# Cross-attention and butterfly feed-forward: q in three stacks, the up table and weights first, low parts on GpSimd

**Trace summary.** The page is one execution under the profiler, slowest core; times in us unless marked ns, Lnnn a source line. Parts: engine busy times, 40 slices in busy tenths (PEclk is TensorE's granted clock), DMA queues, the critical chain, the costliest instruction groups (busy, mean ns, idle before and its releaser), DMA issues.

```text
span 209.3 us, 4722 instructions
## 1 busy us (share of the span) xinstructions
PE 183.0 (87%) x1842; PEld 139.2 (66%) x1842; DVE 138.1 (66%) x316; ACT 121.6 (58%) x246; POOL 119.2 (57%) x96
## 2 busy tenths in 40 slices
PE   0899696799299999999959999878899999999995
PEld 0586373467157767768638677555678697889994
DVE  5683787385138878679648779786688989553111
ACT  1345533676516785865845875858869379991000
POOL 0127390099936999999969989995000190028000
PEclk9999999999759999999999999999999999999999
DMA  6849999999702906909917209000000000000111
GB/s 177 253 109 236 382 240 309 152 233 233 166 4 76 206 6 152 317 17 226 130 62 188 44 18 210 2 3 5 0 5 2 0 3 0 0 0 28 50 50 50
DMA packets 13314, 22.74 MB, mean 109 GB/s; under 512 B 2178, under 2 KB 10500, under 8 KB 12996
## 3 DMA queue, kind: packets, MB, share of 16 engines
q1 hardware_dynamic: 12048, 21.27, 41.8%
q10 hardware_dynamic: 1236, 1.10, 2.1%
HBM read 8.87 MB, written 0.92 MB: 47 GB/s over the span
## 4 chain that ended last, share of the span: by engine, by line
PE 57%; DMA 14%; DVE 11%; ACT 7%; issue 4%; POOL 3%; SPq 2%; DVEq 0%; ACTq 0%; POOLq 0%
PE psum L300 11%; PE psum L594 9%; PE psum L578 8%; PE psum L310 7%; DMA cd_sb<-in_cd 7%; PE psum L351 5%; PE psum L338 5%; PE psum L321 5%; DMA kst<-k_part 4%; ACT qst L669 3%; DVE negmax L865 3%; DMA ctx_sb<-in_ctx 2%; ACT probs L729 2%; PE psum L465 2%; DVE x1T L1141 1%
## 5 line engine op out<-in xcount | busy, mean ns | idle before, releaser
L865 DVE TENSOR_REDUCE negmax<-psum 112x2 f32<-112x750 f32 x64 | 57.2, 928 | 18.0 <-PE psum L321 17.9
L729 ACT ACTIVATE probs<-psum 128x448 f32<-128x448 f32 (+1 forms) x84 | 42.8, 543 | 12.9 <-PE psum L338 11.1
L321 PE MATMUL psum<-kst,qst 96*112 96x375 bf16 x128 | 30.8, 332 | 9.2 <-DMA kst<-k_part 4.5
L300 PE MATMUL psum<-ctx_sb,wk_sb 96*128 96x375 f32 (+1 forms) x64 | 26.8, 549 | 8.7 <-DMA ctx_sb<-in_ctx 6.0
L338 PEld LDWEIGHTS psum<-qst,kst 112*128 112x128 bf16 x384 | 23.3, 98 | 16.1 <-issue 5.7
L338 PE MATMUL psum<-qst,kst 112*128 112x112 bf16 x384 | 31.6, 214 | 2.6 <-ACT probs L729 1.4
L351 PE MATMUL psum<-probs,v_sb 128*17 128x113 f32 (+1 forms) x768 | 24.7, 262 | 0.2 <-DVE o_p L946 0.2
L321 PEld LDWEIGHTS psum<-kst,qst 96*112 96x112 bf16 x128 | 13.6, 132 | 16.0 <-DMA kst<-k_part 4.7
L310 PE MATMUL psum<-wv_sb,ctx_sb 96*128 96x256 f32 (+3 forms) x96 | 23.3, 380 | 0.1
L300 PEld LDWEIGHTS psum<-ctx_sb,wk_sb 96*128 96x128 f32 (+1 forms) x64 | 12.6, 215 | 15.7 <-issue 9.8
L578 PE MATMUL psum<-x1T,wup 128*128 128x384 f32 (+1 forms) x96 | 21.3, 373 | 0.5 <-DVE x1T L1141 0.4
(11 more groups left out here) (115 smaller groups left out, 314.0 us busy)
## 6 DMA issues: line engine op xcount, KB each, us to landing
kst<-k_part SPq DMA_DIRECT2D x42, 192.0 KB, 3.6
ctx_sb<-in_ctx SPq DMA_DIRECT2D x8, 281.2 KB, 7.7
qst<-q_all SPq DMA_DIRECT2D x6, 336.0 KB, 11.4
kst<-u_sb SPq DMA_DIRECT2D x6, 192.0 KB, 8.9
wexp_sb<-in_wexp SPq DMA_DIRECT2D x1, 1028.0 KB, 10.6
wcon_sb<-in_wcon SPq DMA_DIRECT2D x1, 1024.0 KB, 11.8
table<-in_fu SPq DMA_DIRECT2D x1, 1016.0 KB, 7.4
table<-in_fd SPq DMA_DIRECT2D x1, 1016.0 KB, 6.1
```

Of the source, the lines that this page charges most:

```text
L300: last = mm(psum[:, bank, 0:NKV], wk_sb[0:k, kc, mg, :], ctx_sb[b % 3][0:k, kc, :], start=(kc == 0), stop=(kc == 1))
L321: last = mm(psum[0:NQ, MAXB[p % 2] + m, 0:NKV], queries(b)[0:SROW, h, :], kst[0:SROW, b % 3, h, 0:NKV], start=True, stop=True)
L729: af(probs[0:m, s % 6, :, 0:NQ], block_of_scores(s)[0:m], ACT.Exp).then_inc(S["exp_done"], 1)
L865: dve.tensor_reduce(negmax[:, 2 * p:2 * p + 2, 0], psum[0:NQ, bank:bank + 2, 0:NKV], AX.X, ALU.max, negate=True).then_inc(S["s_done"], 1)
```

**Starting point.**

- measured, median of 3 (lowest, highest): 214.96 us (211.95, 215.21)
- the profiled execution, its span: 211.15 us, 209.3 us
- mean granted TensorE clock: 0.982
- PE busy: 183.0 us (87%)
- PE weight load busy: 139.2 us (66%)
- DVE busy: 138.1 us (66%)
- ACT busy: 121.6 us (58%)
- POOL busy: 119.2 us (57%)
- TensorE idle 40.06 to 54.00 us (step 0), 54 to 58 us: 0.7 us, 4.0 us

**Task.**

```python
# x (8, 112, 256), ctx (8, 375, 192), 16 heads of 16, all float32
q = split_heads(layernorm(x) @ Wq + bq)
k, v = split_heads(ctx @ Wk + bk), split_heads(ctx @ Wv + bv)
attn = softmax(clip(q @ k.T * 0.25, -1e4, 1e4))   # 1/375 everywhere if any is NaN
x = x + merge_heads(attn @ v) @ Wo + bo
h = layernorm(x) @ W_exp + b_exp                  # 256 -> 1024
h = butterfly(h, up_weights)                      # 10 stages: pairs at distance 1, 2, ..., 512
h = gelu(h + up_bias)                             # exact
h = butterfly(h, down_weights)
out = x + h @ W_con + b_con + down_bias
```

**Modification.** q gets a third stack (batches 0-1, 2-4, 5-7), the last of which is sent in step 1. The 1 MB table of the up weights is loaded right behind the first loads; the factors of the upper up stages follow W_exp, and W_con with its factors goes behind the second stack of q. The parts of k of batch 1 move from the memory of the up weights to that of the exponentials, whose constant column is set later. The low parts of k of batch 1 and of the last two groups of q go from VectorE to GpSimd, with the remainders in SBUF instead of PSUM. GpSimd builds the block of the up weights first, then the selector rows; its upper stages take the up weights first and W_con second. The last four products of the up weights move into step 0, behind its first scores. The small loads of step 3 are spread over steps 3, 4 and 5.

```diff
-Q_STACKS = [(0, 2), (2, 6)]
+Q_STACKS = Q_TOKENS
...
-        k_part1 = [u_place[:, i * KP:(i + 1) * KP].bitcast(BF16).rearrange("p (m t) -> p m t", m=2) for i in range(3)]
+        k_part1 = [first[0][:, i * KP:(i + 1) * KP].bitcast(BF16).rearrange("p (m t) -> p m t", m=2) for i in range(3)]
         probs = first[0][:, :].rearrange("p (s h t) -> p s h t", s=6, h=GH)
...
+        def rest_of_q(n):
+
+            mg, k = n % 2, Q_TOKENS[n // 2][1]
+            return (psum[:, RINGB[mg], :] if n < 4 else q32[:, mg, :])[:, 0:k * NQ]
...
             load_ctx(1)
+            sp.dma_start(table[:, 0:TW], fu).then_inc(S["up_in"], 16)
...
             stack_q(sp, 0, 2)
-            sp.dma_start(table[:, 0:TW], fu).then_inc(S["up_in"], 16)
             sp.dma_start(wexp_sb[:, :, :], wexp).then_inc(S["wexp_in"], 16)
+            sp.dma_start(cu_sb[:, :, :, :, :], cu).then_inc(S["cu_in"], 16)
...
             load_ctx(2)
-            sp.dma_start(wcon_sb[:, :, :], wcon).then_inc(S["wcon_in"], 16)
-            sp.dma_start(cd_sb[:, :, :, :, :], cd).then_inc(S["wcon_in"], 16)
+            sp.wait_ge(S["ql_done"], 4)
+            for part in range(3):
+                stack_q(sp, 1, part)
             sp.wait_ge(S["sel_done"], 2)
             for slot in (1, 2):
                 sp.dma_start(kst[SROW:KROWS, slot, :, :], kst[SROW:KROWS, 0, :, :]).then_inc(S["sel_in"], 16)
-            sp.wait_ge(S["ql_done"], 6)
-            for part in range(3):
-                stack_q(sp, 1, part)
+            sp.dma_start(wcon_sb[:, :, :], wcon).then_inc(S["wcon_in"], 16)
+            sp.dma_start(cd_sb[:, :, :, :, :], cd).then_inc(S["wcon_in"], 16)
...
-                if b == 0:
-                    sp.dma_start(cu_sb[:, :, :, :, :], cu).then_inc(S["cu_in"], 16)
+                if b == 1:
+                    sp.wait_ge(S["ql_done"], 6)
+                    for part in range(3):
+                        stack_q(sp, 2, part)
...
                 if b == 3:
                     sp.dma_start(bo_sb[:, :], bo.partition_broadcast(P)).then_inc(S["misc_in"], 16)
+                    sp.dma_start(upb_sb[:, :], upb).then_inc(S["misc_in"], 16)
+                if b == 4:
                     sp.dma_start(bcon_sb[:, :], bcon.partition_broadcast(P)).then_inc(S["misc_in"], 16)
                     sp.dma_start(db_sb[:, :], dbias.partition_broadcast(P)).then_inc(S["misc_in"], 16)
-                    sp.dma_start(upb_sb[:, :], upb).then_inc(S["misc_in"], 16)
+                if b == 5:
                     sp.dma_start(wo_sb[:, :, :], wo).then_inc(S["misc_in"], 16)
...
# TensorE, before step 0
-            pe.wait_ge(S["kl_done"], 3)
+            pe.wait_ge(S["k_done"], 3)
             project_v(1, (0, 1), JB)
...
             score_pair(0, 5)
-            score_pair(0, 6)
             pe.wait_ge(S["wexp_in"], 16)
             pe.wait_ge(S["low_up"], LOW - 1)
-            pe.wait_ge(S["ql_done"], 5)
+            pe.wait_ge(S["qr_done"], 5)
             low_up(0)
+            score_pair(0, 6)
+            pe.wait_ge(S["qr_done"], 6)
+            low_up(1)
             score_pair(0, 7)
-            pe.wait_ge(S["ql_done"], 6)
-            for j in range(1, 4):
-                low_up(j)
+            low_up(2)
+            low_up(3)
             transpose_maxima(0)
-            for j in range(4, J):
-                low_up(j)
-            pe.wait_ge(S["u_done"], J)
-            pe.wait_ge(S["sel_done"], 2)
...
# TensorE, step(b)
                 pair(0)
                 pair(1)
+                if b == 0:
+                    for j in range(4, J):
+                        low_up(j)
...
                 pe.wait_ge(S["row_done"], 2 * b + 1)
+                if b == 0:
+                    pe.wait_ge(S["u_done"], J)
+                    pe.wait_ge(S["sel_done"], 2)
                 scores_t(b, 0)
...
# ScalarE
-            act.wait_ge(kst_in[1], SLOTS * landed(1))
             for j in range(4):
                 keep_up(j)
             row_of_maxima(0, 0)
             keep_up(4)
+            row_of_maxima(0, 1)
             keep_up(5)
-            row_of_maxima(0, 1)
...
# VectorE
-            k_low(2, JB)
-            k_low(3, OB)
...
-            q_low(4)
...
-            q_low(5)
...
             find_largest(0)
+            dve.wait_ge(kst_in[1], SLOTS * landed(1))
+            dve.memset(probs[:, :, :, NQ:QW], 1.0 / NKV).then_inc(S["mean_col"], 1)
...
# GpSimd
             pool.wait_ge(S["ln_done"], TILES)
+            pool.wait_ge(S["up_in"], 16)
+            low_stages(False, "low_up")
+            k_low(2)
+            k_low(3)
             pool.wait_ge(S["identb_in"], 16)
+            pool.wait_ge(S["kl_done"], 4)
             selectors(0)
             pool.wait_ge(S["sel_done"], 1)
+            q_low(4)
+            pool.wait_ge(S["ql_done"], 5)
             selectors(1)
             pool.wait_ge(S["sel_done"], 2)
-            pool.wait_ge(S["up_in"], 16)
-            low_stages(False, "low_up")
+            q_low(5)
             pool.wait_ge(S["low_up"], LOW - 1)
-            pool.wait_ge(S["wcon_in"], 32)
+            pool.wait_ge(S["cu_in"], 16)
+            pool.wait_ge(S["u_done"], J)
             pool.wait_ge(S["q_ready"], 6)
             pool.wait_ge(S["xt_ready"], 4)
-            high_stage(wcon_sb[:, :, :], C, cd_sb, True, 2, early=4, late=5)
-            high_stage(wcon_sb[:, :, :], C, cd_sb, True, 1, early=6, late=7)
-            high_stage(wcon_sb[:, :, :], C, cd_sb, True, 0, early=8, late=9)
-            pool.wait_ge(S["cu_in"], 16)
-            pool.wait_ge(S["u_done"], J)
-            high_stage(u_sb[:, :, :], C + 1, cu_sb, False, 0, early=10, late=11)
-            high_stage(u_sb[:, :, :], C + 1, cu_sb, False, 1, early=12, late=13)
-            high_stage(u_sb[:, :, :], C + 1, cu_sb, False, 2, early=14, late=15)
+            high_stage(u_sb[:, :, :], C + 1, cu_sb, False, 0, early=4, late=5)
+            high_stage(u_sb[:, :, :], C + 1, cu_sb, False, 1, early=6, late=7)
+            high_stage(u_sb[:, :, :], C + 1, cu_sb, False, 2, early=8, late=9)
+            pool.wait_ge(S["wcon_in"], 32)
+            high_stage(wcon_sb[:, :, :], C, cd_sb, True, 2, early=10, late=11)
+            high_stage(wcon_sb[:, :, :], C, cd_sb, True, 1, early=12, late=13)
+            high_stage(wcon_sb[:, :, :], C, cd_sb, True, 0, early=14, late=15)
```

More of the change, by code:

```diff
@@ L151, in program @@
             dve_set sel_done sel_in ln_stats ln_rstd ln_done xt_ready xt_done q_ready qh_done qr_done qm_done ql_done
-            q_in0 q_in1 kst_in0 kst_in1 kst_in2
+            q_in0 q_in1 q_in2 mean_col kst_in0 kst_in1 kst_in2
             low_up low_dn u_ready u_done up_high down_high pool_step
@@ L161, in program @@
         ctx_in = [S["ctx_in0"], S["ctx_in1"], S["ctx_in2"]]
-        q_in = [S["q_in0"], S["q_in1"]]
+        q_in = [S["q_in0"], S["q_in1"], S["q_in2"]]
         kst_in = [S["kst_in0"], S["kst_in1"], S["kst_in2"]]
@@ L171, in parts_of_k, with parts_of_q @@
             return k_part1 if b == 1 else k_part
-        def parts_of_q(part, b, k):
-            n = int(b >= Q_STACKS[1][0])
+        def parts_of_q(part, n):
             first, many = Q_STACKS[n]
-            return q_place[part][:, 2 * NQ * first:2 * NQ * (first + many)].rearrange("p (m t) -> p m t", m=2)[
-                :, :, NQ * (b - first):NQ * (b - first + k)]
+            return q_place[part][:, 2 * NQ * first:2 * NQ * (first + many)].rearrange("p (m t) -> p m t", m=2)
         def queries(b):
-            n = int(b >= Q_STACKS[1][0])
-            first = Q_STACKS[n][0]
-            return q_stacks[n][:, :, NQ * (b - first):NQ * (b - first + 1)]
+            n = max(i for i, (first, _) in enumerate(Q_STACKS) if first <= b)
+            t = NQ * (b - Q_STACKS[n][0])
+            return q_stacks[n][:, :, t:t + NQ]
+        def rest_of_q(n):
+            mg, k = n % 2, Q_TOKENS[n // 2][1]
+            return (psum[:, RINGB[mg], :] if n < 4 else q32[:, mg, :])[:, 0:k * NQ]
         def stack_q(queue, n, part):
@@ L190, in stack_q @@
                     queue.dma_start(q_stacks[n][s:SROW:SLOTS, :, :],
-                                    parts_of_q(part, *Q_STACKS[n])).then_inc(q_in[n], 16)
+                                    parts_of_q(part, n)[:, :, :]).then_inc(q_in[n], 16)
         def token_bank(t):
@@ L345, in times_v @@
                     pe.wait_ge(S["o_step"], 4 * b - 2)
+                if g == 0 and not b:
+                    pe.wait_ge(S["mean_col"], 1)
                 for c in range(3):
@@ L424, in _ @@
             score_pair(0, 4)
-            pe.wait_ge(S["kl_done"], 4)
+            pe.wait_ge(S["k_done"], 4)
             project_v(1, (2,), OB)
             score_pair(0, 5)
-            score_pair(0, 6)
             pe.wait_ge(S["wexp_in"], 16)
             pe.wait_ge(S["low_up"], LOW - 1)
-            pe.wait_ge(S["ql_done"], 5)
+            pe.wait_ge(S["qr_done"], 5)
             low_up(0)
+            score_pair(0, 6)
+            pe.wait_ge(S["qr_done"], 6)
+            low_up(1)
```

(68 more changed lines are left out.)

**Effect.** Run time went down by 5.0%.

The changed kernel takes 202.84 us (median of 10, 202.38 to 204.46) against 215.2 us (211.95 to 216.47) before: a ratio of 0.950, 95% interval 0.945 to 0.955. The profiled execution took 203.95 us, its span is 202.1 us. The execution of before that was profiled is one of the shortest of its kernel (211.15 us), so the two spans differ by 7.2 us and the medians by 12.4 us; executions of some kernels here differ by 3 to 4.5 us, and ranges stand beside medians for that reason. The ratios go by the faster executions of each kernel alone, so that 0.950 is not 202.84 / 215.2.

The account below looks back on a forecast made before the run. Bound by TensorE's ordered stream of batch steps, about 14 us each; 6.5 us (step 1, containing step 0's gain) + 2 us (step 4) = 8.5 us of 214.96, so 206.5 us predicted, 202 to 211.3 in 8 of 10 cases.

Parts of the forecast that it names:

- The gain in total: forecast 8.5 us: Whole kernel: 6.5 us from step 1 and 2 us from step 4, of 214.96 us, less a little for the table.
- Step 0 starting 2.5 to 3 us earlier: Before step 0: ScalarE's 2.99 us wait goes and low parts leave VectorE, so step 0 comes 2.5 to 3 us earlier.
- GpSimd's low parts of k coming 1.5 to 2 us earlier: Before step 1: GpSimd waits only for the copied up weights, so its low parts come 1.5 to 2 us earlier.
- Step 1 starting about 6.5 us earlier through a shorter queue: Batch 2's stacks land near 51.5 us instead of 57.95; step 1 starts about 6.5 us earlier, containing step 0's gain.
- one cause of the two given: Before step 1: earlier low parts from GpSimd, and a queue shorter by a third stack of q and the table.
- The stop in step 4, taken as 2.2 us: Step 4: VectorE stood 3.03 us while bias loads moved, TensorE lost about 2.2 us; spread loads bring back most.

**Why the prediction was right in sum, and which terms were wrong.**

**The main cause.** Two of the change's parts make the whole measured gain, and both take a stop of TensorE away. The kernel before with only a third stack of q (its last 1 MB sent in step 1) and with the small loads spread took 202.65 us; the whole change took 202.84 us, and the kernel before 215.2 us. The trace of the kernel before near its median (214.65 us) has both stops: step 1 took 20.13 us and step 4 took 19.70 us; after, they took 14.00 and 15.03 us. 6.1 + 4.7 = 10.8 us is the difference of the two spans (212.8 - 202.1 = 10.7); the rest of the 12.4 us between the medians lies between the traced executions and the median ones.

**The gain in total: forecast 8.5 us, measured 12.4 us.** The direction and the range (202 to 211.3 us) were right, the likeliest time of 206.5 us was 3.7 us too long. By the ratio of 0.950 the gain is 5.0%, against the 4.0% that 8.5 us would be.

**Step 0 starting 2.5 to 3 us earlier: wrong.** The prediction took the lost wait of ScalarE and the work taken off VectorE as time won before step 0. The wait did go, and the first scores for the next batch came 2.5 us earlier (37.57 against 40.06 us); but the first scores of step 0 came at 42.45 us instead of 42.01. The 1 MB table, moving together with the first weights, put off the landing of the bias of q: it landed 10.0 to 10.3 us after its issue in the four traces with the table that early, and 7.4 to 7.7 us after it in the six others. TensorE began the projection of q at 12.98 us instead of 11.43. The last up products and the second row of maxima then stood ahead of step 0 as before. The page "DMA: Bandwidth & Descriptors" of the Trainium skill ("Queues, rings and completion order") says that the queues of SyncE and ScalarE have rings on the same 16 DMA engines; the traces agree, the bias, issued on ScalarE's queue, landing 10.3 instead of 7.7 us after its issue while the table moved on SyncE's. Holding the table back behind the weights brought the first scores of step 0 to 41.19 us, 0.8 us before those of the kernel before, and did not change the median (202.86 us). In all ten traces they lie between 41.2 and 43.0 us, whatever the edit.

**GpSimd's low parts of k coming 1.5 to 2 us earlier: wrong.** They ended at 49.29 us instead of 48.82. GpSimd waited for the copied up products until 41.99 us, as late as it had waited for the factors of W_con (41.53 us).

**Step 1 starting about 6.5 us earlier through a shorter queue: right in mechanism, for one cause of the two given.** Step 1 started at 53.77 instead of 57.98 us, 4.2 us earlier; its stacks were forecast to land near 51.5 us, and transfers moved until 53.5 us. It was the queue alone. With only the third stack of q moved into step 1, and GpSimd's order as before, the wait for the stack of batch 2 fell from 4.51 to 0.21 us and the kernel took 206.32 us. With the whole change but that stack back before step 0, the kernel took 208.77 us with the small loads at the end (a wait of 3.81 us) and 207.48 us with them spread (0.84 us of wait in the one execution traced, of 203.97 us). That 6.5 us is near the 6.1 us by which step 1 became shorter is luck: it counted 2.5 to 3 us of step 0 that did not come, and left out 2 us after the wait that did.

**The stop in step 4, taken as 2.2 us: right in mechanism, mis-sized.** It was sized from one trace, of an execution of 211.15 us. In one of 214.65 us VectorE stood 3.67 us, TensorE 2.68 us, and its clock fell to 0.50, which makes step 4 longer by 5.4 us than in the kernel with the loads spread (19.70 against 14.28). Spreading the loads alone gave 5.4 us; putting them together again in the changed kernel cost 7.1 us at the median and 3.4 us in the shortest execution. This term carries most of what the forecast was short by (5.4 instead of 2 us, of 3.9 us in all). The loads lengthen a stop that is there without them: with them spread or sent later, VectorE still stood 1.2 to 1.5 us in step 4 in four traces of the changed kernel and its variants, and in one of these no small load moved before the end of step 5.

**A stop priced by its length: the price left out.** Step 1 was 6.1 to 6.6 us longer than 14.0 for a wait of 3.8 to 4.5 us, because the matmuls after it ran at half the clock (0.50 from 58 to 62 us in the kernel before). The prediction counted the waits and not what follows them.

**What VectorE waited for** stands in no row; the trace gives its idle time no releaser. The page "Runtime: NRT & Kernel Launch" of the Trainium skill ("Instruction fetch mechanics") says that an engine fetches its instructions in blocks of 16 KiB by a DMA queue of its own, and that a taken branch outside the blocks at hand makes it wait for one. VectorE takes a branch in each step, and the page of the profile has two queues of instruction packets. Of the one with 14 packets of 16 KB none moves during the stops. Of the other, with 16 packets of 8 KB, some do: in the four traces with the small loads together the last of them ended at 105.6, 106.5, 99.3 and 100.6 us, as the loads ran out, and VectorE went on 1.3 to 1.5 us later, at 107.14, 108.08, 100.53 and 102.17 us. With the loads spread one ended at 97.6 us and VectorE went on at 99.06 us. That an instruction block waits behind the small loads fits these times and the runs that moved those loads; that the packets were VectorE's, no run here shows.

**What to carry to other kernels.**

Look at what the transfer queue still holds when a transfer on the critical path is issued: 1 MB that was needed three steps later cost 4 us of waiting and 2 us of slow matmuls. Price a stop of TensorE from rows that show the clock after it, and take a second trace when the profiled execution is at the edge of the measured times. Work moved off an engine is a gain only if that engine's wait ended the stretch; here several such moves together changed nothing that could be measured (202.84 us with them, 202.65 us without).

**What was not expected of the hardware.**

- After a stop of 2.03 us TensorE's granted clock stayed at 1.00; after one of 2.68 us in the same place of the same kernel it was 0.50 for the next 4 us, and after one of 3.54 us too. The two executions differ by 3.5 us (211.15 and 214.65 us). The length of a stop does not decide it alone: after one of 1.70 us before the projection of q, in the trace of the changed kernel, the clock was 0.68 from 12 to 16 us.
- While five loads of 644 KB together, off the data path of VectorE, moved, it stood idle for 2.66, 3.03, 3.67 and 4.00 us in four traces; with the loads spread or sent later, for 0.77 us behind ScalarE in two traces and for 1.20 to 1.50 us in four.
- A margin can hide in a trace: with the third stack early, one execution waited 0.84 us for batch 2 and took 203.97 us, while two others of the same kernel took over 208 us.
